# Tap 1 of the causal convolution computed by ScalarE and GpSimd instead of VectorE

## The edit

ScalarE forms the product of tap 1 for each m into `scr` right after tap 0, and GpSimd adds it to `u` for two m at a time, in its steps 6 and 8. VectorE's step 7 is without a convolution task; taps 2 and 3 stay in its step 8 and wait for GpSimd's additions. Chunk 0 keeps all three taps on VectorE.

```diff
-    4: [("LG", SIDE + 1)], 6: [("CHOOSE", 0)], 7: [("CONV", 1)], 8: [("CONV", 2), ("CONV", 3)],
+    4: [("LG", SIDE + 1)], 6: [("CHOOSE", 0)], 8: [("CONV", 2), ("CONV", 3)],
...
+POOL_STEPS[6] += [("TAP", 0)]
+POOL_STEPS[8] += [("TAP", 1)]
...
+        def taps_before(q):
+
+            return 0 if isinstance(q, int) and q == 0 else KI + KI * (TAPS - 2) * q
...
                     act.activation(u_sb[:, m, :], xin[:, m, 0:CH], ACT.Identity, scale=w_conv[:, m, 0:1],
                                    bias=b_conv[:, m:m + 1]).then_inc(tap0_done, 1)
+                    if not (isinstance(q, int) and q == 0):
+
+                        act.wait_ge(dt_done, KI * q)
+                        act.activation(scr[:, m, :], xin[:, m, 1:1 + CH], ACT.Copy,
+                                       scale=w_conv[:, m, 1:2]).then_inc(tap1_ready, 1)
...
-                        after.pool_task(pool, u, *chunk_of(u, c, par))
+                        q, qpar = chunk_of(u, c, par)
+                        if u[0] == "TAP":
+                            r = slice(MH * u[1], MH * (u[1] + 1))
+                            pool.wait_ge(tap0_done, KI * q + MH * (u[1] + 1))
+                            pool.wait_ge(tap1_ready, KI * (q - 1) + MH * (u[1] + 1))
+                            pool.tensor_tensor(u_sb[:, r, :], u_sb[:, r, :], scr[:, r, :],
+                                               ALU.add).then_inc(tap1_done, 1)
+                        else:
+                            after.pool_task(pool, u, q, qpar)
...
                     if k == 1:
                         ve.wait_ge(tap0_done, KI * q + m + 1)
+                    elif k == 2 and not first:
+                        ve.wait_ge(tap1_done, 2 * (q - 1) + m // MH + 1)
                     else:
-                        ve.wait_ge(conv_step, KI * (TAPS - 1) * q + KI * (k - 2) + m + 1)
+                        ve.wait_ge(conv_step, done + KI * (k - (2 if first else 3)) + m + 1)
```

More of the change, by code:

```diff
@@ L119 @@
 )}
-AHEAD_TOO = AHEAD | {"ABS", "EXP", "LN", "CONV", "SILU", "SOFT"}
+AHEAD_TOO = AHEAD | {"TAP", "ABS", "EXP", "LN", "CONV", "SILU", "SOFT"}
 BEHIND_TOO = BEHIND | {"STATS", "NORM", "RSTD"}
@@ L565, in mamba @@
         tap0_done = sem("tap0_done")
+        tap1_ready = sem("tap1_product_ready")
+        tap1_done = sem("tap1_added")
         conv_step = sem("conv_step")
@@ L750, in task @@
                                    bias=b_conv[:, m:m + 1]).then_inc(tap0_done, 1)
+                    if not (isinstance(q, int) and q == 0):
+                        act.wait_ge(dt_done, KI * q)
+                        act.activation(scr[:, m, :], xin[:, m, 1:1 + CH], ACT.Copy,
+                                       scale=w_conv[:, m, 1:2]).then_inc(tap1_ready, 1)
                 elif kind == "SILU":
-                    act.wait_ge(conv_step, KI * (TAPS - 1) * q + KI * (TAPS - 2) + m + 1)
+                    act.wait_ge(conv_step, taps_before(q) + KI + m + 1 + (KI if isinstance(q, int) and q == 0 else 0))
                     act.activation(u_sb[:, m, :], u_sb[:, m, :], ACT.Silu).then_inc(u_done, 1)
@@ L897, in conv_tap @@
             def conv_tap(q, k):
+                first = isinstance(q, int) and q == 0
+                done = taps_before(q)
                 for m in range(KI):
@@ L907, in conv_tap @@
                 if k == TAPS - 1:
-                    ve.wait_ge(conv_step, KI * (TAPS - 1) * (q + 1))
+                    ve.wait_ge(conv_step, done + KI * (3 if first else 2))
                     ve.tensor_copy(xin[:, :, 0:TAPS - 1], xin[:, :, CH:CH + TAPS - 1]).then_inc(head_done, 1)
```

## The computation

```python
xz = x @ W_in.T
x_in, z = jnp.split(xz, 2, axis=-1)
xc = jnp.moveaxis(x_in, 1, 2)
xc = lax.conv_general_dilated(xc, W_conv, (1,), [(D_CONV - 1, 0)], dimension_numbers=('NCH', 'OIH', 'NCH'), feature_group_count=D_INNER)
xc = xc + b_conv[None, :, None]
xc = jax.nn.silu(xc)
x_conv = jnp.moveaxis(xc, 1, 2)
dt = jax.nn.softplus(x_conv @ W_dt.T + b_dt)
...
def step(h, inp):
    dA_i, dB_i, u_i, C_i = inp
    h = dA_i * h + dB_i * u_i[:, :, None]
    y = jnp.einsum('bdn,bn->bd', h, C_i)
    return (h, y)
```

## Baseline

| | before |
|---|---|
| time, median of 3 | 1811.19 us |
| lowest | 1810.73 us |
| the profiled execution's own time | 1811.11 us |
| its span in the trace | 1809.3 us |
| VectorE (DVE) busy | 1452.7 us, 80% |
| GpSimd (POOL) busy | 1163.3 us, 64% |
| ScalarE (ACT) busy | 891.4 us, 49% |
| TensorE (PE) busy | 1269.2 us, 70% |
| VectorE busy from 450 to 600 us | 143.94 of 150 us |

### One profiled run, no edit

The page is one execution under the profiler, slowest core; times in us unless marked ns, Lnnn a source line. Parts: engine busy times, 40 slices in busy tenths (PEclk is TensorE's granted clock), DMA queues, the critical chain, the costliest instruction groups (busy, mean ns, idle before and its releaser), DMA issues. The chain is left out here.

```text
span 1809.3 us, 25479 instructions
## 1 busy us (share of the span) xinstructions
PE 1269.2 (70%) x5905; PEld 896.7 (50%) x5906; DVE 1452.7 (80%) x2756; ACT 891.4 (49%) x1740; POOL 1163.3 (64%) x790
## 2 busy tenths in 40 slices
PE   4566667658558567666766765755799999999792
PEld 2334434435435444443444453543577777777551
DVE  2699999999999999999999998964355555555597
ACT  3766566656655656755746655411233333333232
POOL 0546645759848848956966976846455555555698
PEclk8878679779688678788867958766899999999896
DMA  7202102103202302302310310229755555555676
GB/s 233 74 20 69 30 18 70 41 27 112 79 18 96 104 1 85 120 12 60 119 39 24 118 63 19 71 89 380 217 169 163 163 166 167 163 166 166 250 242 212
DMA packets 114393, 200.56 MB, mean 111 GB/s; under 512 B 16898, under 2 KB 76548, under 8 KB 114308
## 3 DMA queue, kind: packets, MB, share of 16 engines
q1 hardware_dynamic: 93284, 133.48, 23.9%
q0 software_dynamic: 21024, 66.09, 10.2%
HBM read 124.80 MB, written 74.71 MB: 110 GB/s over the span
## 5 line engine op out<-in xcount | busy, mean ns | idle before, releaser
L854 POOL TENSOR_TENSOR dbu<-dtu,bb 128x1024 f32<-128x1024 f32 x256 | 603.7, 2359 | 313.8 <-DVE hc L942 302.9
L933 DVE TENSOR_TENSOR_SCAN h<-da_ps,carry,dbu 128x512 f32<-128x512 f32 x512 | 627.6, 1267 | 32.2 <-ACT da_ps L792 27.1
L792 ACT ACTIVATE da_ps<-dt,a_neg 128x512 f32<-128x512 f32 x512 | 348.9, 682 | 315.0 <-DVE h L933 313.3
L687 PE MATMUL cb_ps<-bc,sel 128*128 128x512 bf16 x256 | 118.7, 464 | 410.5 <-DVE hc L942 410.4
L1365 POOL DMA_INDIRECT results<-g,place x224 | 214.3, 957 | 202.5 <-issue 123.3
L698 PE MATMUL y_ps<-identity,hc 128*128 128x128 f32 x2048 | 344.5, 325 | 0.0
L698 PEld LDWEIGHTS y_ps<-identity,hc 128*128 128x128 f32 x2048 | 309.3, 171 | 38.5 <-issue 23.9
L942 DVE TENSOR_TENSOR hc<-h,cb_ps 128x1024 f32<-128x1024 f32 x256 | 307.9, 1203 | 5.1 <-DVE masks L502 1.7
L687 PEld LDWEIGHTS cb_ps<-bc,sel 128*128 128x128 bf16 x256 | 26.3, 103 | 524.4 <-DVE hc L942 513.3
L1260 PE MATMUL ps<-wgu,gT 128*128 x896 | 233.6, 384 | 0.8 <-DVE gT L1480 0.8
L396 POOL DMA_INDIRECT expert_rows<-x,rows_at x192 | 193.5, 1008 | 60.2 <-issue 40.7
(11 more groups left out here) (170 smaller groups left out, 1818.5 us busy)
## 6 DMA issues: line engine op xcount, KB each, us to landing
xg<-expert_rows SPq DMA_DIRECT2D x224, 160.0 KB
bb<-b_rows SPq DMA_DIRECT2D x128, 256.0 KB, 3.3
wgu<-results SPq DMA_DIRECT2D x32, 768.0 KB, 4.7
wgu<-guT_d SPq DMA_DIRECT2D x8, 1024.0 KB
expert_rows<-pads POOLq DMA_DIRECT2D x2, 2560.0 KB, 13.5
xT<-xT_d SPq DMA_DIRECT2D x8, 512.0 KB, 3.9
xr<-x_d SPq DMA_DIRECT2D x8, 512.0 KB, 5.1
x_rows<-x SPq DMA_DIRECT2D x8, 512.0 KB, 4.2
```

Of the source, the lines that this page charges most:

```text
L687: pe.matmul(cb_ps[:], sel[:, NST + n:NST + n + 1].to_broadcast([4 * BC, P]), bc3[:, par, :], start=True, stop=True).then_inc(cb_full, 1)
L792: act.activation(da_ps[:, m, :], dt[:, par, mt, :], ACT.Exp, scale=a_neg[:, mt, n:n + 1]).then_inc(da_full, 1)
L854: pool.tensor_tensor(dbu[:, s % 2], dtu[:, MH * half:MH * (half + 1), :], bb[:, n, :].unsqueeze(1).to_broadcast([P, MH, CH]), ALU.mult).th ...
L933: ve.tensor_tensor_scan(h[:, s % HR, m, :], da_ps[:, m, :], dbu[:, s % 2, m, :], carry[:, n, m0 + m:m0 + m + 1], ALU.mult, ALU.add).then_i ...
```

## Expected

The prediction took VectorE to set the pace of the scan stage, roughly the first 1,200 us. It summed 1811.2 - 19.0 + 9.8 + 3.8 = 1805.8 us, predicting 1806 us with a range of 1794 to 1814.

## On the chip

New time over old: 0.9965, so close to no change.

| | before | after |
|---|---|---|
| median | 1811.2 us | 1804.7 us |
| the profiled execution's span | 1809.3 us | 1803.1 us |
| VectorE (DVE) busy | 1452.7 us | 1443.5 us |
| GpSimd (POOL) busy | 1163.3 us | 1196.2 us |
| ScalarE (ACT) busy | 891.4 us | 905.5 us |

The ratio after/before is 0.9965, with a 95% interval of 0.9956 to 0.9974: 6.5 us less, where four multiply-adds in each of seven chunks, 19 us of VectorE's work, had been taken away. One of the eight executions of the kernel before took 2066 us and is left out of the ratio.

The account below looks back on a forecast made before the run.

Parts of the forecast that it names:

- VectorE sets the pace, and 19.0 us are removed: Scan stage: VectorE has hardly a gap; tap 1's four multiply-adds, 2.71 us in step 7, go in seven chunks, 19.0 us.
- ScalarE's products fit into its gaps: Scan stage: ScalarE's four new products, about 0.8 us each, fit its gaps; decays in steps 4 to 6 still come in time.
- 3.5 us too much given back: The forecast's give-back was 13.6 us: VectorE waiting 9.8 us in step 8 and 3.8 us in step 6.
- the two collisions: Late GpSimd dbu multiplies delay VectorE: step 8's taps 1.4 us in seven chunks, step 6's multiplication 0.75 us in five.
- The way to a slower kernel that the prediction named: Products and additions make VectorE's scans wait one addition's length in both steps: 32.9 us come back, time 1825 us.

## Looking back

### Why the prediction was right in its result, and where two of its terms were off

The prediction was 1806 us, 0.3% faster, against 1804.7 us measured, 0.35% faster. The main cause of the small gain: of the 19 us of multiply-adds taken from VectorE, 10.1 came back inside VectorE's own instructions, because GpSimd's two additions in each chunk delay its `dbu` multiplies until they run beside VectorE instructions with two inputs in SBUF, and those instructions then grow by nearly the whole overlap. Such a meeting is called a collision below. With the additions alone left out, and ScalarE's products kept, the kernel took 1793.65 us, 11.0 less than the change.

- *VectorE sets the pace, and 19.0 us are removed.* Right: its multiply-adds fell from 65.0 to 45.9 us with the additions left out, when no collision was left.
- *ScalarE's products fit into its gaps.* This step failed. VectorE's wait for decays grew from 27.1 to 29.1 us, and with the products alone left out it was 27.0. In the chunk of the kernel before that the forecast's rows come from, TensorE's projection was on time, its four matmuls in 1.88 us. Where they took 2.73 us, at a granted clock of 0.68 on average, ScalarE started late, and its product of 0.71 us stood before the decay that the scan needed, which came 0.71 us late. With the products left out and the matmuls as slow (2.79 us) the scan waited 0.16 us.

The two errors had opposite signs, 3.5 us too much given back and 2.0 us overlooked, so that the sum came out closer than its terms. That closeness is luck; that the gain would be a third of the 19 us and not the whole is not, as the two collisions stood where the forecast had put them.

The way to a slower kernel that the prediction named, scans waiting for one addition's length in both steps, did not come about: the wait of the scans for `dbu` was 2.5 us before and 2.4 after. No run brought it about either. What did cost the whole gain was another thing: with taps 2 and 3 moved one step later no multiply-add was stretched any more, yet the kernel took 1812.35 us, because in the step that the taps had left VectorE waited 10.2 us over the seven chunks, 8.6 of them for decays behind ScalarE's table loads for the gate (as its timeline shows; no run took the loads away), and 3.5 us more for TensorE six steps on.

### What to carry to other kernels

Before moving work from VectorE to GpSimd, lay GpSimd's next instruction, not only the moved one, beside VectorE's: what counts is where the queue behind it slips to. In this kernel GpSimd's work cost nothing beside VectorE's scans, which have one input in PSUM (mean 1267 ns before and 1266 with the additions), nor beside a `TENSOR_REDUCE` and a `RECIPROCAL` with one SBUF input each (0.26 and 0.18 us, as before). Beside those with two SBUF inputs nearly all of its remaining time was added to VectorE's, and the trace shows that as a longer instruction with no idle time, so compare minimum, median and maximum of a line and not only its waits. Compare waits by place rather than by the name of what ended them: the same wait was put down to a decay in one run and to `dbu` in the next. And a long task of the bottleneck engine can be cover for another engine's table loads; moving it away to avoid one collision may uncover a dearer wait: here 10.2 us for 7.3.

### What the runs showed of the hardware that was not expected

An instruction of VectorE that meets GpSimd in SBUF loses a little less than the overlap. Three pairs of overlap and loss in the kernel after: 1.29 and 1.11 us, 1.04 and 0.84 (chunk 0), 0.68 and 0.55. A short overlap costs next to nothing: in the kernel before, `dbu` ran 0.14 to 0.21 us into the eight taps of each chunk, and they took 5.36 to 5.39 us, against 5.36 and 5.37 with no overlap at all (taps one step later). It works the other way round as well: a GpSimd multiply of `dtu` that began 0.11 us after a VectorE multiply-add of 0.70 us took 2.81 us, the shape's usual being 2.38:

```profile
614.08 0.70 DVE L907 SCALAR_TENSOR_TENSOR dt<-vb,scr 128x512 f32<-128x512 f32 x1
614.19 2.81 POOL L851 TENSOR_TENSOR dtu<-dt,u 128x1024 f32<-128x1024 f32 x1
```

Which of an instruction's parts goes on while it stands still, no run here shows.
